# Relation scores made inside the attention and relation loops instead of in a stage of their own

## The edit

`lookup_dst` and its stage are removed. The relation part of the score (`rel_step`) is made in the second attention loop: per batch one more load of 512 KB, four ScalarE passes over 2048 columns (the distance to the relation number, then `Relu(1 - distance)`, for two halves of the table), 32 small products on TensorE and one VectorE reduction. The new load stands in SyncE's queue between that of `dlow` and those of the cuts (`cut`), and waits for the passes of the batch before, as there is one buffer. The destination part is made in the relation loop, for the next turn: one load of 512 KB, one `dhot` on VectorE, 16 small products, a reduction and an addition. The products of `W3` with `a` and of the relation rows with `w_rel` move from the second epilogue into the first attention loop (`RelationScores`). In both attention loops the one-hot `hot` is made by one operation per step instead of one per four steps.

```diff
         self.srel = sb(ctx, "srel", [P, 2])
+        self.w_score = sb(ctx, "w_score", [P, 2, 2])
...
-def lookup_dst(k, node, out_step, rel):
-    k.phase()
...
+class RelationScores:
+    def __init__(self, k, ctx):
...
+    def load(self, sp):
+        k = self.k
+        sp.dma_start(self.w3[:, :, :], k.a["L1_gnn_W3"].rearrange("(q p) n -> p q n", p=P)).then_inc(self.s_in, 16)
+        sp.dma_start(self.arow[:, :], k.a["L1_gnn_a"].rearrange("n o -> (n o)").partition_broadcast(P)).then_inc(self.s_in, 16)
+        sp.wait_ge(self.s_zero, 1)
+        sp.dma_start(self.rel[:, 0, :], k.a["L1_gnn_rel_emb"][0:P, :]).then_inc(self.s_in, 16)
+        sp.dma_start(self.rel[0:REL - P, 1, :], k.a["L1_gnn_rel_emb"][P:REL, :]).then_inc(self.s_in, 16)
+    def zero(self):
+        self.k.nc.vector.memset(self.rel[:, :, :], 0.0).then_inc(self.s_zero, 1)
+    def vector(self, dve, link):
+        k, v = self.k, self.k.nc.vector
+        dve.wait_ge(self.s_in, 16 * 4)
+        link(v.tensor_tensor(self.w3[:, :, :], self.w3[:, :, :], self.arow[:, :].unsqueeze(1).to_broadcast([P, 6, 3 * D]), ALU.mult))
+        link(v.tensor_reduce(self.wv[:, :], self.w3[:, :, :], AX_X, ALU.add))
+        for q in range(2):
+            v.tensor_copy(self.wb[:, q, :], self.wv[:, 4 + q:5 + q].to_broadcast([P, P])).then_inc(self.s_wb, 1)
+        link(v.tensor_copy(k.w_score[:, :, :], self.wv[:, 0:4].rearrange("p (m c) -> p c m", m=2)))
+        dve.wait_ge(self.s_wp, 1)
+        link(v.tensor_copy(self.wrow[:, :], self.wps[:, :, :].rearrange("p q n -> p (q n)")))
+        link(v.tensor_tensor(self.rel[:, :, :], self.rel[:, :, :], self.wrow[:, :].unsqueeze(1).to_broadcast([P, 2, D]), ALU.mult))
+        link(v.tensor_reduce(k.srel[:, :], self.rel[:, :, :], AX_X, ALU.add))
+    def tensor(self, pe):
...
@@ -951,10 +917,16 @@
                     after(sp, s_dhot, j - 1)
                     src = k.dlo_d[j * U:(j + 1) * U, :] if isinstance(j, int) else k.dlo_d[bass.ds(j * U, U), :]
                     sp.dma_start(dlow[h][:, :], src.rearrange("s e -> (s e)").partition_broadcast(P)).then_inc(s_dlow[h], 16)
+                    if C == 1:
+                        after(sp, s_away, 2 * j)
+                        src = k.elo_d[j * U:(j + 1) * U, :] if isinstance(j, int) else k.elo_d[bass.ds(j * U, U), :]
+                        sp.dma_start(elow[:, :], src.rearrange("s e -> (s e)").partition_broadcast(P)).then_inc(s_elow, 16)
                     after(sp, s_most, j - 1)
                     for c in range(C):
                         src = k.cut_d[:, j * U:(j + 1) * U, :] if isinstance(j, int) else k.cut_d[:, bass.ds(j * U, U), :]
                         sp.dma_start(cut[h][c * U:(c + 1) * U, :, :], src.rearrange("d s e -> s d e")).then_inc(s_cut[h], 16)
+                    if relation is not None and isinstance(j, int) and j == 1:
+                        relation.load(sp)
                 batches(sp, body)
...
                 for r in range(RB):
                     hand((0, r))
+                def rel_away(b, x):
+                    j = number(b)
+                    act.wait_ge(s_elow, 16 * (j + 1))
+                    after(act, s_ehot, 2 * j + x)
+                    settled(act, k.passed)
+                    nc.scalar.activation(away[:, :], elow[:, :], ACT.Abs, scale=-1.0, bias=part2[:, x:x + 1]).then_inc(s_away, 1)
+                def rel_hot(b, x):
+                    j = number(b)
+                    act.wait_ge(s_away, 2 * j + x + 1)
+                    after(act, s_rvals, j)
+                    settled(act, k.passed)
+                    nc.scalar.activation(ehot[:, x, :], away[:, :], ACT.Relu, scale=-1.0, bias=1.0).then_inc(s_ehot, 1)
...
                             weights(m)
+                        if C == 1 and exists(b):
+                            if u == 5:
+                                rel_away(b, 0)
+                            if u == 7:
+                                rel_hot(b, 0)
+                            if u == 9:
+                                rel_away(b, 1)
+                            if u == 11:
+                                rel_hot(b, 1)
...
                 split_table(k, link, k.node_s[:, HEADS:HEADS + C, :], rest[:, :, :],
                             [dtab[:, :, m, :].rearrange("p b c -> p c b") for m in range(3)])
+                if C == 1:
+                    link(v.tensor_scalar(part2[:, 1:2], k.iota_part[:, :], float(P), None, ALU.add))
+                if relation is not None:
...
                 def prepare(b, g):
                     j = number(b)
-                    after(dve, s_mm, (j - 1) * U + 4 * g + 4)
-                    v.tensor_tensor(hot[:, 4 * g:4 * g + 4, :], k.iota_row[:, 0:P].unsqueeze(1).to_broadcast([P, 4, P]),
-                                    cols(k.dst_step, j * U + 4 * g, 4).unsqueeze(2).to_broadcast([P, 4, P]),
+                    after(dve, s_mm, (j - 1) * U + g + 1)
...
                         if exists(b):
-                            if u % 4 == 0:
-                                prepare(b, u // 4)
+                            prepare(b, u)
...
                         if exists(m):
                             chain_piece(m, u)
+                        if C == 1 and exists(before) and u == 2:
+                            rel_values(before)
+                def rel_values(b):
+                    j = number(b)
+                    dve.wait_ge(s_rvals, j + 1)
+                    settled(dve, k.passed)
+                    v.tensor_reduce(cols(k.rel_step, j * U, U), pr[:, 0:U * 3].rearrange("p (u m) -> p u m", m=3),
+                                    AX_X, ALU.add).then_inc(s_rel, 1)
                 dve.wait_ge(s_zero, 1)
+                if relation is not None:
+                    relation.vector(dve, link)
                 batches(dve, body)
                 blocks = blocks_of(k, mybir.EngineType.DVE, STEPS // LEAD, n=LEAD, behind=LEAD)
                 for u in range(LEAD):
                     add((TURNS // RB - 1, RB - 1), U - LEAD + u, blocks[u])
...
@@ -1197,6 +1203,17 @@
                                                         start=True, stop=True)
                             if u == 8:
                                 last.then_inc(s_vals, 1)
+                        if C == 1 and 11 <= u <= 14 and exists(b):
+                            if u == 11:
+                                pe.wait_ge(s_ehot, 2 * number(b) + 2)
+                                after(pe, s_rel, number(b))
+                                settled(pe, k.passed)
+                            for x in range(4 * (u - 11), 4 * (u - 10)):
+                                for y in range(2):
+                                    last = nc.tensor.matmul(pr[:, 3 * x:3 * x + 3], ehot[:, y, x * P:(x + 1) * P], rtab[:, y, :],
+                                                            start=(y == 0), stop=(y == 1))
+                            if u == 14:
+                                last.then_inc(s_rvals, 1)
...
-                        if u % 4 == 0:
-                            pe.wait_ge(s_hot, 4 * j + u // 4 + 1)
-                            if C > ON_ACT:
-                                pe.wait_ge(s_wd, 4 * j + u // 4 + 1)
+                        pe.wait_ge(s_hot, n + 1)
...
-                dve.wait_ge(s_in, 16 * 6)
-                link(v.tensor_tensor(w3[:, :, :], w3[:, :, :], arow[:, :].unsqueeze(1).to_broadcast([P, 6, 3 * D]), ALU.mult))
-                link(v.tensor_reduce(wv[:, :], w3[:, :, :], AX_X, ALU.add))
-                for q in range(2):
-                    v.tensor_copy(wb[:, q, :], wv[:, 4 + q:5 + q].to_broadcast([P, P])).then_inc(s_wb, 1)
-                v.tensor_copy(w[:, :, :], wv[:, 0:4].rearrange("p (m c) -> p c m", m=2)).then_inc(s_wb, 1)
-                dve.wait_ge(s_wp, 1)
...
-    with ExitStack() as inner:
-        rest_of_score = k.sb(inner, "rest_of_score", [P, STEPS])
-        lookup_dst(k, k.node_s[:, HEADS, :], rest_of_score, k.srel[:, :])
-        relation_steps(k, acc, rest_of_score)
+    relation_steps(k, acc)
     return acc
-def relation_steps(k, acc, rest_of_score):
...
+            def _(sp):
+                def body(i):
+                    after(sp, s_dhot, i)
+                    src = k.dlo_d[i * U:(i + 1) * U, :] if isinstance(i, int) else k.dlo_d[bass.ds(i * U, U), :]
+                    sp.dma_start(dlow[:, :], src.rearrange("s e -> (s e)").partition_broadcast(P)).then_inc(s_dlow, 16)
+                turns(sp, TURNS, body)
...
             @block.vector
             def _(dve):
+                link = Chain(dve, s_dve)
+                split_table(k, link, k.node_s[:, HEADS, :], trest[:, :], [dtab[:, :, m] for m in range(3)])
+                nc.vector.memset(ed[:, :], 0.0).then_inc(s_zero, 1)
                 nc.vector.memset(acc[:, :, :], 0.0).then_inc(s_zero, 1)
                 nc.vector.memset(rows[:, :, ONES:W], 1.0).then_inc(s_zero, 1)
-                dve.wait_ge(s_zero, 2)
+                dve.wait_ge(s_zero, 3)
```

(141 more changed lines are left out.)

3 lines of the change are left out of this document (removed).

## What the kernel has to compute

```python
# attention, C heads: es, ed are per-node scores
e = leaky_relu(es[src] + ed[dst], 0.2)
w = exp(e - segment_max(e, dst)[dst])
out = segment_sum(h[src] * w, dst) / segment_sum(w, dst)
# relation layer
W = (W3 @ a)[:, 0]
w_src, w_dst, w_rel = W[:d], W[d:2 * d], W[2 * d:]
rel_e = rel_emb[etype]                       # 200 relations
score = h[src] @ w_src + h[dst] @ w_dst + rel_e @ w_rel
alpha = exp(leaky_relu(score))
alpha = alpha / alpha                        # the sum runs over one element
msg = (h[src] + rel_e) @ weight_neighbor * alpha
agg = segment_sum(msg, dst)
node_repr = relu(agg) + where(in_deg > 0, h @ loop_weight, h @ evolve_loop_weight)
```

## Baseline

| | before |
|---|---|
| median of 3 runs, us | 4297.3 (4296.76 to 4297.65) |
| profiled execution, its own time, us | 4285.8 |
| its span, us | 4284.0 |
| TensorE busy | 2833.7 us (66%) |
| VectorE busy | 2825.6 us (66%) |
| ScalarE busy | 2068.8 us (48%) |
| GpSimd busy | 2512.3 us (59%) |
| mean granted TensorE clock | 0.781 |

### One profiled run, no edit

How to read it: one execution, slowest core, us unless ns; L and a number is a source line. 1 busy time by engine, 2 the same in 40 slices (tenths; PEclk the granted TensorE clock), 3 DMA queues, 4 the chain that set the end, 5 groups by cost and what they waited for, 6 DMA issues and landing times. The chain is left out here.

```text
span 4284.0 us, 77646 instructions
## 1 busy us (share of the span) xinstructions
PE 2833.7 (66%) x11878; PEld 1664.9 (39%) x11879; DVE 2825.6 (66%) x8157; ACT 2068.8 (48%) x7236; POOL 2512.3 (59%) x2516
## 2 busy tenths in 40 slices
PE   3566677766762566666676672766587777777775
PEld 1444444444441344444444441445322222222254
DVE  3366666666668756666666666656777777777745
ACT  0277777777772333333333330210366666666632
POOL 0377777777760277777777772000477777777710
PEclk8777777777776867777667765875699999999987
DMA  1544444444430344444444433258433333333321
GB/s 34 173 127 129 126 127 127 128 126 126 127 104 28 106 122 125 124 124 124 126 131 124 125 108 106 70 200 293 126 105 105 105 105 105 106 105 105 106 82 60
DMA packets 226491, 503.76 MB, mean 118 GB/s; under 512 B 63303, under 2 KB 118677, under 8 KB 226405
## 3 DMA queue, kind: packets, MB, share of 16 engines
q0 software_dynamic: 119808, 329.87, 27.9%
q1 hardware_dynamic: 99541, 166.43, 11.8%
q10 hardware_dynamic: 7056, 6.53, 0.4%
HBM read 469.46 MB, written 33.16 MB: 117 GB/s over the span
## 5 line engine op out<-in xcount | busy, mean ns | idle before, releaser
L972 POOL DMA_INDIRECT ring<-h_rows,idx x1664 | 1689.4, 1015 | 840.4 <-issue 371.0
L1231 PE MATMUL sum<-ring,hot 128*128 128x264 f32 (+1 forms) x3328 | 1356.0, 548 | 39.8 <-ACT ring L1023 11.9
L1635 POOL DMA_INDIRECT rows<-x_rows,idx x832 | 787.1, 946 | 647.2 <-SPq L1624 386.8
L1023 ACT ACTIVATE ring<-ring 128x64 f32<-128x64 f32 (+1 forms) x4160 | 1163.3, 364 | 0.1
L1075 DVE TENSOR_TENSOR acc<-acc,sum 128x264 f32 (+1 forms) x1664 | 700.8, 421 | 665.7 <-PE sum L1231 574.2
L1747 PE MATMUL sum<-rows,hot 128*128 128x458 f32 x1664 | 797.5, 615 | 262.7 <-DVE hot L1704 255.2
L1231 PEld LDWEIGHTS sum<-ring,hot 128*128 128x128 f32 x3328 | 789.0, 263 | 242.7 <-issue 44.0
L1747 PEld LDWEIGHTS sum<-rows,hot 128*128 128x128 f32 x1664 | 281.5, 200 | 778.1 <-DVE hot L1704 481.5
L1713 DVE TENSOR_TENSOR acc<-acc,sum 128x458 f32 x832 | 523.6, 629 | 52.1 <-DVE acc L1713 21.6
L1651 ACT ACTIVATE distance<-iota_row,et_step 128x200 f32<-128x200 f32 x832 | 374.0, 450 | 26.5 <-issue 19.7
L1044 DVE TENSOR_TENSOR hot<-iota_row,dst_step 128x512 f32<-128x512 f32 x416 | 281.7, 677 | 105.1 <-PE sum L1231 98.7
(11 more groups left out here) (271 smaller groups left out, 3076.4 us busy)
## 6 DMA issues: line engine op xcount, KB each, us to landing
dlow<-dst_local_by_step SPq DMA_DIRECT2D x156, 512.0 KB, 3.8
ring<-h_rows,idx POOLq DMA_INDIRECT x1664
dlow<-relation_by_step SPq DMA_DIRECT2D x52, 512.0 KB
rows<-x_rows,idx POOLq DMA_INDIRECT x832, 2.8
h_rows<-hout ACTq DMA_DIRECT2D x49, 130.0 KB, 3.1
h_rows<-hout SPq DMA_DIRECT2D x49, 128.5 KB, 2.5
x_rows<-xin SPq DMA_DIRECT2D x49, 128.5 KB, 2.2
x_and_loop_rows<-x_all SPq DMA_DIRECT2D x7, 896.0 KB
```

The lines of the kernel that those rows point to most:

```text
L972: pool.indirect_dma_start(out=ring[:, r * U + u, 0:D + C], out_offset=None, in_=rows_d, in_offset=bass.IndirectOffsetOnAxis(ap=idx[:, r * ...
L1023: last = nc.scalar.activation(ring[:, slot, o], ring[:, slot, o], ACT.Copy, scale=ring[:, slot, D + c:D + c + 1])
L1231: nc.tensor.matmul(ps[u % 4][:, 0:W], hot[:, u, :], ring[:, r * U + u, :], start=True, stop=True).then_inc(s_mm, 1)
L1635: pool.indirect_dma_start(out=rows[:, u, 0:D + 1], out_offset=None, in_=k.x1_d, in_offset=bass.IndirectOffsetOnAxis(ap=idx[:, u:u + 1], ax ...
```

## On the chip

The kernel now needs 0.82% more time.

| | before | after |
|---|---|---|
| median of 4 runs each, us | 4297.0 (4295.3 to 4297.7) | 4331.4 (4325.1 to 4340.7) |
| profiled execution, its own time, us | 4285.8 | 4334.2 |
| its span, us | 4284.0 | 4332.4 |
| ScalarE busy | 2068.8 us (48%) | 2450.8 us (57%) |

The kernel became slower by 0.8%: ratio 1.0082, 95% interval 1.0063 to 1.0102. What follows splits the 48.

The account below looks back on a forecast made before the run. Three loops bound by GpSimd, a gather every 1.25 us; after the change the second waits for SyncE's cuts. 4297 - 196 - 14 - 35 + 250 + 15 + 10 + 5 = 4332 us, range 4240 to 4400.

Parts of the forecast that it names:

- The lookup stage and the products leave the serial part: Between second attention loop and relation loop: removing the lookup saves 196 us, moving products out of the second epilogue 14.
- SyncE waits for the second distance pass: Second attention loop: cuts issued only after that ScalarE pass; 26.0 us per batch against 21.1, 250 us over 51 batches.
- the way from the pass to the scan: Second attention loop, loading the cuts: 0.7 us to issue and 3 to 4 to land, with 512 KB ahead.
- ScalarE's passes of 2.0 us fit beside the rest: Second attention loop: ScalarE's passes of 2048 columns take about 2.0 us each, by their slope from 64 to 256 columns.
- One-hots per step stretch fewer gathers: First attention loop: one-hots per step end the gather stretching under VectorE's four-step ones, saving about 35 us.
- 15 us of stretched gathers: Relation loop: a dhot per turn on VectorE stretches the gathers, adding 15 us in all.
- 10 us of fuller VectorE: Relation loop: VectorE's added 1.3 us a turn just about fits into 70.7 us of waiting in 35 turns; adds 10.
- 5 us of later start: Relation loop: a later start adds 5 us.
- The way to not slower: Second attention loop: cuts land in time or the chain catches up, 250 us fall away, about 4080; faster 0.22, within 0.2% 0.05.

## Review

### Why the prediction was right

The prediction was 4332 us and the measured median 4331.4. The mechanism that it named is the one that the runs show, but that the two figures agree within 1 us is luck. Its terms add up to 35 us, and the traces show 48: -208 where it had -210, -37 for -35, +268 for +250 and +25 for +30. The medians differ by 34 only because the profiled execution of before lies 12 us below its median.

The main cause of the outcome is the late load of the cuts (`cut`, 8 KB per batch, read by the scans that open the chain to the weights) in the second attention loop. That loop's batches took 26.51 us against 21.26 before, 51 x 5.25 us = 268 us in all, and this is more than the removed stage and products gave back. With the cuts issued ahead of the waiting load of the relation numbers, and nothing else changed, the kernel took 4021 us, 0.938 of the kernel before, at 20.53 us per batch. With a second buffer in place of that order it took 4026 us, 308 us less than the changed kernel on the same chip. The wait thus costs 308 us; the loop lost only 268 because the one-hots per step work the other way: with the cuts in time its batches take 20.53 us with them and 21.25 with four-step ones.

Point by point:

- **The lookup stage and the products leave the serial part: 196 + 14 = 210 us.** From the second loop's last exponents to the relation loop's first gather the time fell from 460.0 to 251.9 us: 208. Right.
- **SyncE waits for the second distance pass (the third of ScalarE's four passes over the relation numbers) before it can issue the cuts.** Right, and the step that decided the sign. The prediction had that pass done 10.5 us after the weights, the scan at 14.5, then 11.2 us to the exponents: 26.0 us per batch. The trace has 10.2, 15.15 and 11.1, and 26.55 between two weights. The term mis-sized here is the way from the pass to the scan, 4.9 us instead of 4.0 (the cuts were issued after 0.46 us, and 4.46 passed until the scan). Over 51 batches that alone is 46 us too little; the earlier pass, the shorter chain and a batch before of 21.26 us instead of 21.1 took back 28, and so 268 were measured for 250.
- **ScalarE's passes of 2.0 us fit beside the rest.** They took 1.99 and 1.89. Shortened to 128 columns with the cuts in time, they saved at most 6 us (4021 to 4016). They matter only because SyncE waits for them.
- **One-hots per step stretch fewer gathers: 35 us in the first loop.** It got 36.8 us shorter, but that the figure fits is luck: two misses cancel. With the one-hots put back to four steps at a time and all else kept, the loop got 47.7 us longer, and 44.4 in the same comparison with the cuts in time, so the one-hots were worth 44 to 48 us, not 35. And the products of W3 with a and of the relation rows, which moved into this loop and for which the prediction put nothing, cost the difference: with four-step one-hots the changed loop ended at 1369.3 and 1364.5, where the loop before ended at 1358.4, 6 to 11 us. The traces show where: the products stand ahead of the first chain, and the first weights are made at 210.2 us instead of 200.6. Over both loops, with the cuts in time, the one-hots are worth 81.5 us (4102.8 against 4021.3); the prediction counted them in the first loop only.
- **The relation loop: 15 us of stretched gathers, 10 us of fuller VectorE, 5 us of later start, 30 in all.** Measured 25.0. The gathers' busy time rose from 787.1 to 799.0 us, 12. The first score came 28.1 us after the first gather instead of 22.5, 5.6 for the later start: the tables, `dhot` and the first products now stand ahead of it. What remains is 7 us, where the prediction had 10 for fuller VectorE; no run separated it.
- **The way to not slower, about 4080 us with the cuts in time.** Not what happened, but the two runs that brought the cuts in time show its size: 4021 and 4026. The prediction had counted no stretching saved in the second loop; with it (0.72 us per batch, 37 us) its figure would have been about 4045, 0.941 of the kernel before, against the measured 0.938.

How gathers come to be stretched shows best on the moved products, in the first loop after the change. VectorE's timeline and GpSimd's:

```profile
189.68 4.96 DVE L751 TENSOR_TENSOR w<-w,a_row 128x4608 f32<-128x4608 f32 x1 [1.74 <-DMA rel_rows<-in_L_gnn_rel_emb_dram]
194.68 4.95 DVE L752 TENSOR_REDUCE w_a<-w 128x6 f32<-128x4608 f32 x1
```

```profile
189.92 5.54 POOL L944 DMA_INDIRECT ring<-h_rows,idx  x1 [0.30 <-issue]
```

The gather that started under the multiplication, which reads two tiles from SBUF, ended 0.8 us after it (195.46 against 194.64) instead of after 0.95 us; the reduction of the same length stretched none of the gathers beside it (0.94 and 0.95 us each). The four-step one-hot is such an operation too, of 0.68 us, four times a batch. The Trainium skill, page "SBUF — State Buffer", section "Who interferes with whom", says that a VectorE instruction with two SBUF inputs contends with a GpSimd instruction that reads SBUF, and that a reduction never contends. This trace agrees: the gathers read their indices from SBUF, and the case above has 5.54 us against 0.95. The same section infers that `tensor_tensor` spares descriptor generation; for these indirect gathers, which also read their indices, the measured 5.54 us decides against that. The one-hot per step, one input and a scalar per partition, comes off better: 961 to 974 ns a gather in the attention loops at GpSimd's pace, where 946 is the mean in the relation loop before and 1010 to 1029 the figure beside four-step one-hots. These runs changed the form and the length of the operation together, so how much of the gain is due to which is not shown.

### What to carry to other kernels

When a load is put into the queue of an engine that issues in order, read what its wait does to the loads behind it: here a 512 KB load, whose work costs 6 us at most while it holds up nobody, held back one of 8 KB that opens the longest chain, and that alone turned a gain of 6% into a loss of 0.8%. Give such a load a buffer more, or put it last. Before judging added work by its busy time, follow for each of its waits who else stands behind the waiter; and where a software-driven gather sets the pace, look at which VectorE operations run beside it, since here one with two SBUF inputs slowed it, and the same one-hots made step by step with a per-partition scalar slowed it less.

### What the runs showed of the hardware

In SyncE's queue a wait is what costs: with the cuts first and with two buffers, the cuts still follow a load of 512 KB within 1 us, and the batch takes 20.53 and 20.47 us, as they are issued long before their scan. In the changed kernel, where the scan waits for them, they needed 4.1 us from issue to landing in the two batches from 2000 to 2045 us.

The granted TensorE clock in the second loop was lower with the late cuts: 0.63 on average from 1500 to 2400 us against 0.72 with the cuts first and before. From 2009 to 2021 us after it was 0.50, the 1.2 GHz level, after seven microseconds in which TensorE was busy for 0.24.

```profile
2002.00:2009.00 7.00, 0.24 (x2) 0.00 (x0) 0.75 (x3) 6.39 (x9) 3.72 (x4) 0.67 0.67 192
2009.00:2021.00 12.00, 10.20 (x55) 6.79 (x56) 8.21 (x37) 0.53 (x3) 6.04 (x7) 0.50 0.28 86
```

These are the windows of after: stretch, length, busy us of PE, PEld, DVE, ACT and POOL, granted clock, DMA share and GB/s. The clock was at that level with the cuts first, too, from 2021 to 2034 us (0.50). Nor did it lengthen the batch by the chain from the scan to the exponents: that took 11.1 us after and 11.2 before, with the granted clock at 0.50 in both (2036 to 2047 and 2020 to 2031 us). No run held the clock fixed.
